# The second batch's x copied by another engine, one weight transpose moved into the ring, and the opening of the score loop reordered

**Trace summary.** The page is one execution under the profiler, slowest core; times in us unless marked ns, Lnnn a source line. Parts: engine busy times, 40 slices in busy tenths (PEclk is TensorE's granted clock), DMA queues, the critical chain, the costliest instruction groups (busy, mean ns, idle before and its releaser), DMA issues.

```text
span 200.1 us, 3896 instructions
## 1 busy us (share of the span) xinstructions
PE 178.2 (89%) x1321; PEld 89.6 (45%) x1321; DVE 147.9 (74%) x273; ACT 135.4 (68%) x302; POOL 56.9 (28%) x153
## 2 busy tenths in 40 slices
PE   0699889989999998998989899899999999999940
PEld 0344756544433243543434334364446665744520
DVE  2668535897676999787897999659947733399994
ACT  2030477889778677887878978858763466769891
POOL 8997100076310111111103111105400223011663
PEclk9999999999999999999999999999999999999995
DMA  4999605993998000000000000000000000000002
GB/s 145 355 391 331 225 11 181 272 223 108 291 247 193 16 3 5 0 5 3 2 5 0 2 5 3 2 7 0 3 0 2 0 0 3 0 0 0 2 3 106
DMA packets 7822, 15.76 MB, mean 79 GB/s; under 512 B 1210, under 2 KB 3194, under 8 KB 7546
## 3 DMA queue, kind: packets, MB, share of 16 engines
q1 hardware_dynamic: 7546, 15.37, 25.6%
q0 software_dynamic: 256, 0.13, 0.2%
HBM read 10.68 MB, written 4.72 MB: 77 GB/s over the span
## 4 chain that ended last, share of the span: by engine, by line
PE 63%; DVE 21%; ACT 6%; DMA 4%; issue 4%; SPq 1%; POOL 0%; DVEq 0%; POOLq 0%; ACTq 0%
PE bank L767 12%; DVE maxes L1496 10%; PE bank L737 10%; PE bank L997 7%; PE bank L847 6%; PE bank L725 6%; DMA hyper<-in_L_cond_Wdd 4%; PE bank L544 3%; PE bank L971 3%; DVE hyper L1501 2%; PE bank L748 2%; PE bank L818 2%; PE bank L649 2%; ACT spare L1127 1%; PE bank L627 1%
## 5 line engine op out<-in xcount | busy, mean ns | idle before, releaser
L1496 DVE TENSOR_REDUCE maxes<-bank 128x2 f32<-128x1024 f32 x64 | 77.1, 1223 | 13.3 <-PE bank L725 13.1
L1274 ACT ACTIVATE probs<-bank 128x512 f32<-128x512 f32 x128 | 68.7, 599 | 15.4 <-PE bank L737 12.2
L737 PE MATMUL bank<-Qst,Kst 64*128 64x512 f32 x128 | 43.6, 463 | 0.0
L767 PE MATMUL bank<-probs,Vst 128*32 128x256 f32 (+1 forms) x448 | 39.2, 421 | 3.0 <-DVE hyper L1501 2.9
L725 PE MATMUL bank<-Kst,Qst 64*128 64x512 f32 x128 | 39.9, 453 | 1.0 <-DVE maxes L1496 1.0
L737 PEld LDWEIGHTS bank<-Qst,Kst 64*128 64x128 f32 x128 | 18.7, 184 | 22.7 <-ACT probs L1274 14.4
L414 POOL CAST max_split<-maxes 128x8 fp32r<-128x8 f32 x16 | 3.0, 189 | 61.0 <-DVE maxes L1496 61.0
L725 PEld LDWEIGHTS bank<-Kst,Qst 64*128 64x128 f32 x128 | 15.9, 184 | 6.9 <-DVE maxes L1496 5.2
L767 PEld LDWEIGHTS bank<-probs,Vst 128*32 128x32 f32 x448 | 9.0, 107 | 20.5 <-ACT probs L1274 13.3
L422 POOL COPY Vst<-spare 128x36 f32<-128x36 f32 x32 | 6.6, 219 | 31.8 <-PE bank L767 31.8
L997 PE MATMUL bank<-up_T,hT 128*128 128x512 f32 x32 | 14.9, 599 | 0.0
(11 more groups left out here) (203 smaller groups left out, 273.0 us busy)
## 6 DMA issues: line engine op xcount, KB each, us to landing
hyper<-in_L_cond_Wdd SPq DMA_DIRECT2D x4, 512.0 KB, 6.1
hyper<-in_L_cond_Wdu SPq DMA_DIRECT2D x4, 512.0 KB, 8.5
kept_rows<-Qst SPq DMA_DIRECT2D x8, 256.0 KB, 3.7
kept_rows<-hyper SPq DMA_DIRECT2D x8, 256.0 KB, 3.2
Qst<-kept_rows SPq DMA_DIRECT2D x2, 512.0 KB, 8.8
Kst<-kept_rows SPq DMA_DIRECT2D x2, 512.0 KB, 9.5
Qst<-kept_rows SPq DMA_DIRECT2D x2, 320.0 KB, 5.3
Kst<-kept_rows SPq DMA_DIRECT2D x2, 320.0 KB, 6.9
```

What stands on the lines that cost most here:

```text
L737: pe.matmul(ring_bank(key), Kst[at:at + SEP, pair, c * P:(c + 1) * P], Qst[at:at + SEP, pair, :], start=True, stop=True).then_inc(S["ring_ ...
L767: mm = pe.matmul(OT_BANK[VW * j:VW * (j + 1), at:end], Vst[:, c, j, :], probs[:, c % 2, j, at:end], start=c == 0 and half != 1, stop=c == ...
L1274: act.activation(probs[:, c % 2, j, :], ring_bank(("e", g, c, j)), ACT.Exp, scale=ATTN_SCALE).then_inc(S["ring_done"], 1)
L1496: dve.tensor_reduce(maxes[:, pair % 2, :, t], S_BUF[n % 2][:, :].rearrange("p (q k) -> p q k", k=L), AX_X, ALU.max).then_inc(S["s_maxed"], 1)
```

**Old kernel.**

| | before |
|---|---|
| time, median of three runs | 201.97 us |
| the profiled execution's own time | 202.0 us |
| its span in the profile | 200.1 us |
| TensorE matmul busy | 178.2 us (89%) |
| VectorE busy | 147.9 us (74%) |
| ScalarE busy | 135.4 us (68%) |
| mean granted TensorE clock | 0.986 |
| chain that ended last, by engine | PE 63%, DVE 21%, ACT 6%, DMA 4%, issue 4% |

**Task.**

```python
def _L0(x, h_lang, Wd, bd, Wu, bu, Wdd, bdd, Wdu, bdu):
    Wd_b = Wd + ((h_lang @ Wdd.T + bdd) * 0.1).reshape(B, BN, D)
    Wu_b = Wu + ((h_lang @ Wdu.T + bdu) * 0.1).reshape(B, D, BN)
    down = relu(einsum('bld,bnd->bln', x, Wd_b) + bd)
    return x + einsum('bln,bdn->bld', down, Wu_b) + bu

def _L1(x, t, ...):
    h = gamma_a * rmsnorm(x) + beta_a            # gamma, beta, alpha: t @ w.T, per batch
    q, k, v = split(h @ W_q.T), split(h @ W_k.T), split(h @ W_v.T)
    attn = softmax(sqrt(16 / 128) * einsum('bnqd,bnkd->bnqk', q, k))
    x = x + alpha_a * (merge(einsum('bnqk,bnkd->bnqd', attn, v)) @ W_o.T)
    h = gamma_f * rmsnorm(x) + beta_f
    return x + alpha_f * (silu(h @ gate_w.T) * (h @ hidden_w.T) @ out_w.T + out_b)

x = _L3(_L2(_L1(_L0(x)))) # _L2: quantised gated feed-forward, _L3: layer norm with a conditioned shift
```

**Modification.** VectorE in place of ScalarE copies the transposed x of batch 1 out of PSUM, after `first_block(0)` and ahead of `x_plus_bias(1)`. The transpose of the first half of the gate and hidden weights (`feed_forward_weights(0)`) leaves its place ahead of the first layout and its own bank, and becomes a turn of the ring after score unit 5; its copy by ScalarE goes behind `normalised(1)`, ahead of `max_out(0)`. The layout of pair 1's queries stands ahead of `l0_up(1, 1)`, that of its keys right after score unit 0. The value products of batch 0 are made in two pieces of two tiles, after units 4 and 7. ScalarE lays out pair 1 ahead of the squares of batch 1, and VectorE takes the two small steps of batch 1 after unit 2. The ring has one turn more in its opening, so every later turn falls on the next bank of the three.

```diff
-OPENING = [("x", 1, 0), ("x", 1, 1), ("x", 2, 0), ("x", 2, 1), ("max", 0), ("norm",)]
+OPENING = [("x", 1, 0), ("x", 1, 1), ("x", 2, 0), ("x", 2, 1), ("weights", 0), ("max", 0), ("norm",)]
...
             def feed_forward_weights(f):
-                if f == 0:
-                    pe.wait_ge(S["x1_done"], NT // 2)
-                    to = bank[0]
-                else:
-                    ring_free(pe, ("weights", f))
-                    to = ring_bank(("weights", f))
+                ring_free(pe, ("weights", f))
+                to = ring_bank(("weights", f))
...
-            def value_products(b):
+            def value_products(b, ts=range(NT)):
...
-                for t in range(NT):
+                for t in ts:
                     last = pe.matmul(to[:, t * D:(t + 1) * D], hT[:, b, t * P:(t + 1) * P], qkvoT[:, 2, :],
                                      start=True, stop=True)
-                last.then_inc(S["ring_filled" if b else "v_mm"], 1)
+                if t == NT - 1:
+                    last.then_inc(S["ring_filled" if b else "v_mm"], 1)
...
                     pe.wait_ge(S["choose_ready"], 2 * len(TERMS))
-                    pe.wait_ge(S["ff_evac"], 1)
+                    pe.wait_ge(S["x1_done"], NT)
...
                 queries_or_keys(0, o)
-            feed_forward_weights(0)
             transpose_small(1)
             lay_out(0, 0)
             l0_up(1, 0)
             lay_out(0, 1)
+            lay_out(1, 0)
             l0_up(1, 1)
-            lay_out(1, 0)
...
             scores_for_max(0)
+            lay_out(1, 1)
+            scores_for_max(1)
             condition_columns(1)
-            scores_for_max(1)
-            lay_out(1, 1)
-            value_products(0)
             scores_for_max(2)
             beside_scores(("x", 2, 0))
             scores_for_max(3)
             beside_scores(("x", 2, 1))
             scores_for_max(4)
+            value_products(0, (0, 1))
             scores_for_max(5)
+            beside_scores(("weights", 0))
             beside_scores(("max", 0))
             scores_for_max(6)
             beside_scores(("norm",))
             scores_for_max(7)
+            value_products(0, (2, 3))
             scores_for_exp(0, 0, 0)
...
             relu(0)
-            x_out(1)
...
-            weights_out(0)
             small_out(1)
             act.wait_ge(S["first_mm"], 1)
             act.activation(Qst[:, 0, :], bank[2], ACT.Copy).then_inc(S["q_first"], 1)
+            laid_out(1, 0)
+            laid_out(1, 1)
             squares(1, x1, "x1_done")
             root_of_mean(1)
-            laid_out(1, 0)
-            laid_out(1, 1)
             act.activation(warm[:, :], eps[:, :], ACT.Exp)
             laid_out(2, 0)
             laid_out(2, 1)
             normalised(1, x1)
+            weights_out(0)
             max_out(0)
             second_features()
...
             first_block(0, range(NT))
+            dve.wait_ge(S["x_tr"], 2)
+            dve.tensor_copy(xT[:, 1, :], bank[5]).then_inc(S["x_evac"], 1)
             x_plus_bias(1)
...
                 row_max(n)
-                if n == 0:
+                if n == 2:
                     conditioned_columns(1)
-                if n == 1:
                     first_root(1)
```

More of the change, by code:

```diff
@@ L627, in feed_forward_weights @@
                     last = pe.transpose(to[:, m * P:(m + 1) * P], src[m], ident[:, :])
-                last.then_inc(S["ring_filled" if f else "ff_tr"], 1)
+                last.then_inc(S["ring_filled"], 1)
             def magnitude():
@@ L831, in project @@
                 pe.wait_ge(S["gates_applied"], 2 * B)
-                pe.wait_ge(S["ff_evac"], 2)
+                pe.wait_ge(S["ff_evac"], 1)
                 for t in range(NT):
@@ L1152, in weights_out @@
                 key = "weights", f
[L1153 to L1157, removed]
+                act.wait_ge(S["ring_filled"], TURN[key] + 1)
+                src = ring_bank(key)
                 dst = (gate_hiddenT[:, 0, :], gate_hiddenT[:, 1, :], out_T[:, 1].rearrange("p m d -> p (m d)"),
                        up_T[:, 0, :], up_T[:, 1, :])[f]
-                act.activation(dst, src, ACT.Copy).then_inc(S["ring_done" if f else "ff_evac"], 1)
+                act.activation(dst, src, ACT.Copy).then_inc(S["ring_done"], 1)
             def magnitude_out():
-                act.wait_ge(S["ff_tr"], 2)
+                act.wait_ge(S["ff_tr"], 1)
                 act.activation(absw[:, 1:2], bank[3][:, 0:1], ACT.Copy, scale=1.0 / (D * FF)).then_inc(S["ff_evac"], 1)
@@ L1617, in quantised_down_weights @@
             def quantised_down_weights():
-                dve.wait_ge(S["ff_evac"], 2)
+                dve.wait_ge(S["ff_evac"], 1)
                 dve.tensor_scalar(absw[:, 2:3], absw[:, 1:2], CLIP, None, ALU.max).then_inc(S["down_steps"], 1)
```

**After the run.** Change in run time: -0.39%.

The changed kernel takes 200.88 us (median of 16 runs, 200.46 to 201.83) against 201.81 us for the kernel before (16 runs, 201.30 to 202.54). The ratio is 0.9961 with a 95% interval of 0.9949 to 0.9973: 0.79 us faster, 0.54 to 1.03 us (1 less the ratio, times 201.8 us; the plain difference of the two medians is 0.93 us). The profiled execution took 200.87 us; its span is 198.9 us.

The account below looks back on a forecast made before the run. It took a relay between engines from 24 to 46 us as the bound: 0.5 us plus 0.7 us gained, 1.2 in all, of which 0.7 stays after part is given back; 202.0 - 0.7 = 201.3 us, range 200.5 to 202.3.

Parts of the forecast that it names:

- The copy of x: Opening: with the copy on idle VectorE, batch 0's squares start earlier; reciprocal from 26.7 to about 26.2, queries and keys 0.5 us earlier.
- The weights ahead of the first layout: Ahead of the first layout TensorE loses 0.44 us transposes and most of 0.35 us issue, ScalarE a 0.59 us copy: 0.7 us.
- What is given back before the first exponential: Between unit 5 and first exponential: transposes, half the value products and the 0.59 us weight copy leave 0.7 of 1.2 us.
- That the shift lasts to the end: From the first exponential TensorE and VectorE are bound by throughput, so the 0.7 us should last to the end.
- The strongest way to the other side: ScalarE hands over no earlier, moved work paid in full, ring turns bring waits: 202.6 us; slower by over 0.2% 0.16.

**Why the prediction was right in its time and wrong in three of its terms.**

The main cause of the 0.79 us is two pieces of work that left the single chain between the first layer and the first scores: ScalarE's 0.60 us copy of batch 1's x, and the transpose and copy of the first feed-forward weight. With the copy moved alone the opening (first up product to second transpose of the maxima) was 0.73 us shorter; with both moved, and the old order of everything else, 1.30 us shorter, against 1.26 us for the whole change. Of this, 0.42 us was lost in the last microseconds of the kernel, because VectorE has one instruction more. That leaves 0.84 us by the profiles and 0.79 us by the timed runs.

**The copy of x, forecast 0.5 us: right in its mechanism, too small.** It was to let the squares of batch 0 start earlier, with VectorE's addition of the bias as the next limit, ending near 26.1 us. The profile after has that addition from 24.92 to 25.60 us and the reciprocal at 25.52 us: 0.92 us earlier than before, counted from the first up product. The next limit was TensorE's own list instead: transposes, columns and down products ran without a gap to 26.75 us, and only then came the transposes of the norm. So the queries and keys started 5.14 us after the first up product instead of 5.86 us: 0.72 us of the 0.92 us.

**The weights ahead of the first layout, forecast 0.7 us: right, 0.86 us.** From the start of queries and keys to the first score unit the time fell from 34.59 - 28.84 = 5.75 us to 32.74 - 27.85 = 4.89 us, and with the old order of layouts kept it was 33.36 - 28.47 = 4.89 us too. It is the 0.44 us of transposes and the 0.35 us that the profile names "issue", and the rest in the first layout. The "issue" was a wait: before, the first layout had to wait for ScalarE's copy of the weight, which ran from 31.35 to 31.94 us, and the layout started at 32.04 us; the low part of the queries, which it also needs, VectorE had made by 31.32 us. The forecast named the 0.35 us and the 0.59 us copy as two losses side by side, but most of the first lies within the second. The Trainium skill, page "Perfetto Trace Analysis", section "Identifying Dependency Chains", says that an instruction that waits on several engines may have separate semaphore instructions ahead of it. The first layout waits on ScalarE and VectorE both; the rows shown here do not show such inserted instructions.

**What is given back before the first exponential, forecast 0.5 us of 1.2: too large.** The first score unit came 1.58 us earlier (11.61 us down to 10.03 us after the first up product) and the first exponential's scores 1.26 us earlier (from 43.68 us to 42.15 us, less the 0.27 us by which this profile was ahead at the first up product), so 0.32 us was given back. The forecast took 0.5 us for the transposes, half of the value products and ScalarE's weight copy together, and had ScalarE's list as what counts there. But ScalarE had stood idle 0.64 us ahead of its copy of the maxima; in the changed kernel the weight copy ran from 39.74 us and the maxima at 40.35 us, and TensorE set the pace there with an unbroken run. The loss belongs to the weights: with the copy of x moved alone, the 0.72 us gained at the queries and keys was still 0.73 us at the end of the opening, while with all but that copy the 0.87 us gained at the first score unit was down to 0.53 us. From the first score unit to the first exponential's scores TensorE was busy 8.58 of 9.09 us before and 9.29 of 9.41 us after: the moved work took up idle time first and lengthened the stretch only by the rest. With all value products in one piece behind score unit 7, the opening was 0.45 us longer, so the half that stands behind unit 4, where VectorE's maxima set the pace, is nearly free.

**The reordering was not priced apart, and no gain from it can be seen.** With the x copy and the weights moved and all else in the old order, the first score unit came 10.02 us after the first up product against 10.03 us, and the opening took 22.24 us against 22.28 us.

**That the shift lasts to the end: this step failed.** It lasted through some 147 us to within 0.02 us, so no cost of the ring's later turns on other banks shows, and then 0.42 us went in the last stretch. VectorE's last residual starts 0.40 us behind the step before it in the chain where it was 0.17 us, and its last mean and variance 0.39 us where it was 0.22 us. The first is a later start, partly idle; the second lies within the record of VectorE's own step before it, which lasts 0.62 us instead of 0.45 us. What brings this about is that VectorE has one instruction more. With a one-element copy added to the kernel before, and nothing else, the last stretch went from 3.31 to 3.72 us and the time rose by 0.42 us (0.18 to 0.69 us). With batch 1's bias addition moved from VectorE to GpSimd in the changed kernel it went back to 3.31 us, and that kernel was 1.15 us faster than the kernel before (0.85 to 1.43 us). TensorE's clock is not the cause: in the changed kernel's profile the last four products took 0.61 us, and the granted clock from 188.5 to 193.0 us was 0.89 of full speed on average; but with the copy of x moved alone they took 0.40 us as before, the clock was 1.00 there, and the last stretch was 3.72 us all the same.

That the gain came out near the forecast (0.79 us against 0.7 us, 200.88 us in a range of 200.5 to 202.3 us) is in part luck, as two errors cancelled: the opening gained 1.26 us and not 0.7 us, and the end lost 0.42 us that was not foreseen. The strongest way to the other side, ScalarE handing over no earlier and new waits from the moved ring, did not come about in either half.

**What to carry to other kernels.**

When a relay between engines sets the pace, list what each engine does between two steps of it: work that only stands in line there is worth its full length once it moves to an engine or a time with idle, and costs at the new place only what exceeds that idle time. Time that the profile calls "issue" in front of an instruction with several waits should be checked against the last writer of each of them before it is taken for overhead; here 0.35 us of it was a wait for another engine's copy. And when a gain seen in the opening does not arrive at the end, compare the last microseconds too: here one instruction more on VectorE cost 0.42 us some 170 us behind the edit, and a kernel with an equal count of instructions is a cheap control.

**What was not expected of the hardware.**

The eight profiled kernels have two counts of VectorE instructions and fall in two groups, whatever else differed: with 273 the last stretch, from ScalarE's root of batch 0's variance to VectorE's last outputs, took 3.31 us each time (three of three kernels), with 274 it took 3.71 to 3.73 us (five of five). One of the steps of this stretch shows a longer record as well, 0.45 us with the old count and 0.62 us with the new one:

```profile
193.97 0.45 DVE L1598 SCALAR_TENSOR_TENSOR xnorm<-x,mv,w_sq 128x128 f32<-128x128 f32 x1
```

```profile
194.06 0.62 DVE L1595 SCALAR_TENSOR_TENSOR xnorm<-x,mv,w_sq 128x128 f32<-128x128 f32 x1
```

The first line is from VectorE's timeline of the changed kernel with one instruction less, the second from that of the changed kernel. That one VectorE instruction more or less in the opening does it is shown; how is not. A wait came and went with the instruction in these kernels, so the two are not told apart. The Trainium skill, page "Runtime: NRT & Kernel Launch", section "Instruction fetch mechanics", says that an engine's instructions are fetched in blocks while it runs, and that crossing a block's edge is mostly hidden. An edge of a block near these steps that one more instruction moves would fit, but no run here shows where the fetches fall, and whether other counts move the loss elsewhere was not tried.

Another possible cause is that VectorE and GpSimd hinder each other. In all eight profiles GpSimd begins its four additions of the shift 0.59 to 0.60 us after the last residual but one. VectorE's last residual starts 0.02 us before them with 273 instructions and 0.20 to 0.21 us behind them with 274, and the step of 0.45 or 0.62 us lies beside them too. Two such instructions started 0.04 to 0.05 us apart in the weights' scaling near 137 us as well: in seven profiles VectorE's took 0.78 to 0.79 us and GpSimd's 0.45 to 0.46 us, in the eighth 0.49 us and 0.76 us, so that one of them was 0.3 us longer each time. No run here moved GpSimd's additions away from the last steps, so this stays untested as well.
